# Two regrouped schedules in a transformer kernel: where the next batch's projections stand among the attention work, and how two chained layer norms get their roots

## The chip, the cores and the metric

The kernel runs on one core of a Trainium2 chip. The metric is the device time of one execution in microseconds (us). A core has five engines, each with a queue of its own that it works off in order: TensorE (PE, matmuls and transposes), VectorE (DVE), ScalarE (ACT), GpSimd (POOL) and SyncE (SP, which issues DMAs). They wait for each other by semaphores.

## What is computed

`x` holds 8 batches of 512 tokens with 128 features. The reference is a chain of residual blocks:

```python
x = x + 0.5 * _L0_ffn_ref(_layernorm(x), ...)     # top-1 of 8 experts
x = x + _L0_attn_ref(_layernorm(x), ...)          # 6 layers, windowed attention (125 back) and feed-forward
x = x + 0.5 * _L0_ffn_ref(_layernorm(x), ...)     # the same experts again
x = x + 0.5 * _L1_ffn_ref(_layernorm(x), ...)     # a causal block with a mixture of 8 experts
x = x + _L1_attn_ref(_layernorm(x), ...)          # a recurrence over 512 steps
x = x + 0.5 * _L1_ffn_ref(_layernorm(x), ...)     # the causal block again
```

Both blocks that follow a top-1 expert block start with a layer norm of their own, so after each of them two norms stand in a row: first the plain `_layernorm(x)`, then the norm of the block with its own scale `g` and shift `b`. The 6-layer block adds a position table (`pos_emb`) after that. In the 6 layers each head has 8 features and 16 heads; scores are taken against the last 125 positions.

## The kernel before, in words

`X` is the residual stream in on-chip memory, 32 tiles of 128 tokens (`TILES`), 4 of them to a batch (`TPB`). Phases are separated by barriers over all engines. Two places matter.

**The layer pipeline.** The 6 layers times 8 batches are 48 stages. A stage `s` has two units (`u = 2s + r`), one for each half of the heads, and a unit has four items `i` (one query tile each), each in two halves. The order of work on all engines is written out once, in `LayerPipeline`, and each engine walks the same list. In each half-item TensorE does a "bracket": score matmuls for an item five ahead (line 1210, `score`) and the turned scores of the present item (line 1220, `turned_score`), which ScalarE exponentiates (line 1759, `probs`). In the first half it then multiplies probabilities with values (line 1259, `values`). After that come the shared pieces that the list names for the place `(r, i, half)`: among them, for the next stage `n = s + 1`, the transposed rows (`zT`, line 1101), the key and query projections of both head halves (`k`, `q`, line 1143) and the value projection (`v`, line 1149), and for the present stages the turned maxima (`max0`, `max1`, line 1158), the turned sums (`od`, line 1165), the turned heads (`oT`, line 1101 too), feed-forward parts (lines 1190 and 1200) and so on.

TensorE's results go to two rings of PSUM banks: four D banks, which VectorE empties, and three A banks (4, 5, 7), which ScalarE empties. `ring_a` makes TensorE wait, before it writes the A ring's use number `n`, until ScalarE has done use `n - 3`. The numbers follow from the same written list. ScalarE empties a key projection with one activation (line 1732, plus a small one on line 1731 in two batches of a layer), a query projection with two (line 1723, one for each of two head interleavings). Besides, ScalarE applies norms (line 1777) and copies sums (line 1771) at fixed places: after the exponentials of `(r, 1, 0)` and before those of `(r, 1, 1)`. Scores of unit `2n` begin at the bracket of `(0, 3, 0)` of the stage before, because of the lead of five items; there TensorE waits for the keys and queries of stage `n` to be in place (`consumed_a`).

**The end of the top-1 expert phase** (`routed_experts`, run twice: `use` 0 before the layers, `use` 1 before the causal block). After the experts' rows are written out, GpSimd issues 32 indirect DMAs (line 1020, `gather`), four to a batch, that bring each token's row back into `Y`. VectorE adds them into `X` (line 2411) and takes mean and variance (lines 2030 and 2034). Then GpSimd computes reciprocal roots by Newton steps for 16 tiles at a time (`roots`): first that of the variance, then, from the variance and that root, in closed form, the root which the second norm needs (`r2`). VectorE scales with it once (line 2419), multiplies with the scale row (line 2429) and adds the shift (line 2430). For `use` 1 the first norm's output is needed too and is written by a scaling of its own. GpSimd's order is: gathers of batches 0 to 4, roots of batches 0 to 3, gathers of batches 5 to 7, roots of batches 4 to 7.

`rsqrt(n, at)` is the general helper on GpSimd: it waits for one VectorE batch of variances (`var_ready`), does the Newton chain (`newton_rows`, 14 small instructions, lines 866 to 884 in the kernel before) and signals `rstd_ready`. On VectorE `stats_of(src)` takes mean and variance of one batch, `applied(dst, src)` waits for `rstd_ready` and scales, `affine_by` multiplies with one row and adds another.

Of the kernel before, what the change touches and what calls it, by code (L numbers as in the profile page):

```python
# [20 lines left out]
ALU = mybir.AluOpType  # L21
# [4 lines left out]
BATCHES, TOKENS = 8, 512  # L26
# [172 lines left out]
class LayerPipeline:  # L199
# [59 lines left out]
    def shared(self, u, i, half):  # L259

        s, r = divmod(u, 2)
        at, uses = (r, i, half), []
        if (i, half) == (0, 0) and u < self.UNITS:
            uses.append(("D", "max1", u))
        if (i, half) == (3, 0) and u + 1 < self.UNITS:
            uses.append(("D", "max0", u + 1))
        if (i, half) == (2, 0) and 0 < u <= self.UNITS:
            uses.append(("D", "od", u - 1))
        n = s + 1
        if n < self.STAGES:  # L270
            uses += {(0, 0, 0): [("A", "zT", n)], (0, 0, 1): [("A", "k", n, 0)], (0, 1, 1): [("A", "q", n, 0)],
                     (0, 2, 1): [("A", "q", n, 1)], (1, 0, 1): [("A", "k", n, 1)],
                     (1, 1, 1): [("A", "v", n)]}.get(at, [])
        if at == (0, 3, 1) and 0 <= s - 1 < self.STAGES:
            uses.append(("A", "oT", s - 1))
        if at == (1, 2, 1) and 0 <= s - 2 < self.STAGES:
            uses.append(("A", "zT2", s - 2))
        if at == (1, 3, 1) and s % BATCHES == 2 and s // BATCHES + 1 < LAYERS:
            uses.append(("D", "prep", s // BATCHES + 1))
        if (r, i) == (0, 0) and 0 <= s - 3 < self.STAGES:  # L280
            uses.append(("D", "down", s - 3, half))
        return uses
# [37 lines left out]
class RoutedPhase:  # L320
# [9 lines left out]
    def __init__(self, sem):  # L330
        self.cleared = sem("s_cleared")
        self.consts = sem("s_consts")
        self.one_hot = sem("s_one_hot")
        self.counted = sem("s_counted")
        self.routed = sem("s_routed")
        self.scattered = sem("s_scattered")
        self.x_in = [sem(f"s_x_in{k}") for k in range(self.MOVES)]
        self.w_in = [sem(f"s_w_in{k}") for k in range(self.RING)]
        self.T_done = sem("s_T_done")
        self.T_ev = sem("s_T_ev")  # L340
        self.up_done = sem("s_up_done")
        self.gelu_done = sem("s_gelu_done")
        self.down_done = sem("s_down_done")
        self.y_ev = sem("s_y_ev")
        self.y_out = sem("s_y_out")
        self.g_in = [sem(f"s_g_in{b}") for b in range(BATCHES)]
        self.var_ready = sem("s_var_ready")
        self.rstd_ready = sem("s_rstd_ready")

    def tile(self, use, j):  # L350
        return SLOTS * use + j
# [41 lines left out]
def build(nc, d, out):  # L393
    ctx = ExitStack()
    with ctx:
# [405 lines left out]
        def _(pool):  # L801
# [61 lines left out]

            def newton_rows(n, at):

                chain.add(pool.tensor_scalar(nv[:, 0:n], mv[:, at:at + n, 1], EPS, None, ALU.add))
                chain.join()
                return root_of(n, rstd[:, at:at + n])

            def root_of(n, y):  # L870

                w, t = nv[:, 0:n], nt[:, 0:n]
                gate(pool)
                chain.add(pool.tensor_scalar(y.bitcast(I32), w.bitcast(I32), -0.5, MAGIC, ALU.mult, ALU.add))
                for k in range(3):
                    chain.join()
                    chain.link(pool.tensor_tensor(t, y, y, ALU.mult))
                    chain.add(pool.tensor_tensor(t, t, w, ALU.mult))
                    chain.join()
                    gate(pool)  # L880
                    chain.link(pool.tensor_scalar(t, t, -0.5, 1.5, ALU.mult, ALU.add))
                    if k < 2:
                        chain.add(pool.tensor_tensor(y, y, t, ALU.mult))
                return pool.tensor_tensor(y, y, t, ALU.mult)
# [126 lines left out]
            def routed_experts(use):  # L1011
# [9 lines left out]
                                                bass.IndirectOffsetOnAxis(ap=slot_of[:, t:t + 1], axis=0))\  # L1021
                            .then_inc(S1.g_in[b], 16)

                def roots(half):

                    n, at = TILES // 2, TILES // 2 * half
                    once, twice, t = rstd[:, at:at + n], r2[:, at:at + n], nt[:, 0:n]
                    pool.wait_ge(S1.var_ready, BATCHES * use + BATCHES // 2 * (half + 1))
                    chain.link(newton_rows(n, at))
                    chain.link(pool.tensor_tensor(t, once, once, ALU.mult))  # L1030
                    chain.link(pool.tensor_tensor(t, t, mv[:, at:at + n, 1], ALU.mult))
                    chain.link(pool.tensor_scalar(nv[:, 0:n], t, EPS, None, ALU.add))
                    chain.link(root_of(n, twice))
                    pool.tensor_tensor(twice, twice, once, ALU.mult).then_inc(S1.rstd_ready, 1)

                pool.wait_ge(S1.y_out, 16 * S1.MOVES * (use + 1))
                for b in range(5):
                    gather(b)
                roots(0)
                for b in range(5, BATCHES):  # L1040
                    gather(b)
                roots(1)

            for s in (cau.od_ev, cau.shared_ev):
                pool.sem_inc(s, START)
# [52 lines left out]
        def _(pe):  # L1098
# [5 lines left out]
            def layers():  # L1104
# [32 lines left out]

                def project(k, n, r):
                    bank = ring_a("qk"[k], n, r)
                    if r == 0:  # L1140
                        consumed_a("zT", n)
                        consumed_d("prep", n // BATCHES)
                    pe.matmul(ps[:, bank, :], wqks[n // BATCHES % 2][:, 2 * k + r, :], zT[0], start=True, stop=True)\  # L1143
                        .then_inc(L.a_done, 1)
# [79 lines left out]
                def bracket(u, i, half):  # L1224
# [5 lines left out]
                    if scored:  # L1230
                        if ahead % L.ITEMS == 0 and half == 0:
                            n, r = divmod(ahead // L.ITEMS, 2)
                            consumed_a("k", n, r)
                            consumed_a("q", n, r)
                        for g in gs:
                            score(ahead, g, 0, ring_d("S", ahead, g))
                    if u < L.UNITS:
# [783 lines left out]
        def _(dve):  # L2021
# [377 lines left out]
                        chain.link(m)  # L2399
                m.then_inc(S1.routed, 1)  # L2400

            def routed_experts(use):
                for g in range(S1.GROUPS):
                    dve.wait_ge(S1.down_done, S1.tile(use, TPB * (g + 1)))
                    dve.tensor_copy(XS[:, TPB * g:TPB * (g + 1), :],
                                    ps[:, 3 + g % 2, :].rearrange("p (i k) -> p i k", k=P)).then_inc(S1.y_ev, 1)

                def summed(b):
                    dve.wait_ge(S1.g_in[b], 16 * TPB * (use + 1))
                    for t in range(TPB * b, TPB * (b + 1)):  # L2410
                        chain.add(dve.scalar_tensor_tensor(out=X[:, t, :], in0=Y[:, t, :], scalar=r1[:, t:t + 1],
                                                           in1=X[:, t, :], op0=ALU.mult, op1=ALU.add))
                    chain.join()
                    norm_stats(lambda t: X[:, TPB * b + t, :], TPB, TPB * b, S1.var_ready)

                def scaled(dst, b, by):

                    for t in range(TPB * b, TPB * (b + 1)):
                        chain.add(dve.tensor_scalar(dst[:, t, :], X[:, t, :], mv[:, t, 0:1], by[:, t:t + 1],
                                                    ALU.subtract, ALU.mult))  # L2420

                def normed(b):
                    if use:
                        scaled(A, b, rstd)
                    dst, g, shift = (H, arow[:, 2, :], row(arow[:, 3, :])) if use else (A, crow[:, 0, :], pos[:])
                    scaled(dst, b, r2)
                    chain.join()
                    x = tiles(dst, b)
                    chain.link(dve.tensor_tensor(x, x, row(g), ALU.mult))
                    chain.add(dve.tensor_tensor(x, x, shift, ALU.add))  # L2430

                half = BATCHES // 2
                for b in range(half + 1):
                    summed(b)
                dve.wait_ge(S1.rstd_ready, 2 * use + 1)
                for b in range(half):
                    normed(b)
                for b in range(half + 1, BATCHES):
                    summed(b)
                dve.wait_ge(S1.rstd_ready, 2 * use + 2)  # L2440
                for b in range(half, BATCHES):
                    normed(b)
                chain.join()

            def expert_pre(v0, first):
                use = v0 // BATCHES
# [61 lines left out]
            barrier(dve, PH_MOE1)  # L2508

            chain.link(dve.tensor_tensor(pos[:], pos[:], row(arow[:, 1, :]), ALU.add))  # L2510
            chain.link(dve.tensor_tensor(pos[:], pos[:], row(crow[:, 1, :]), ALU.add))
            routed_experts(0)
            barrier(dve, PH_MOE1 + 1)
            barrier(dve, PH_INIT)
            layers()
            barrier(dve, PH_LAYERS)
            expert_pre(BATCHES, False)
            barrier(dve, PH_MOE2)
            routed_experts(1)
            barrier(dve, PH_MOE2 + 1)  # L2520

            def causal_block(use, ph):
# [193 lines left out]
```

## Time and profile before

| what | value |
|---|---|
| median of 3 runs | 5883.27 us (5880.53 to 5883.42) |
| profiled execution, its own time | 5883.27 us |
| its span, first to last instruction | 5881.5 us |
| busy: PE, DVE, ACT, POOL | 74%, 58%, 43%, 30% |
| mean granted TensorE clock | 0.864 |
| layer pipeline | about 309 to 2440 us |
| end of the first expert phase | about 234 to 309 us |
| end of the second expert phase | about 2723 to 2805 us |

The profile's page has the span in 40 slices of 147 us; digits are busy tenths. Timelines list instructions by their start; "x2" means that two of one kind were merged in a line, and the square bracket gives idle time before it and who ended it. A matmul in fp32 leaves two records. The ends of matmuls are modelled, so a PE wait is read from the distance between starts rather than from idle time. The profiled execution's own time is 1.8 us above its span and equals the median of the runs.

### The profile page before, as it was taken

What the parts mean: (1) busy time and instruction counts of PE and PEld (TensorE: products, weight loads), DVE (VectorE), ACT (ScalarE), POOL (GpSimd) and SP (SyncE); (2) the same over time, 40 slices, a digit from 0 to 9 for tenths busy, and PEclk for the clock granted to TensorE, in tenths of its full rate; (3) what the DMA queues carried; (4) which work ended last, traced back from release to release, by engine and by line L of the source; (5) the groups of instructions that cost most, each with busy time, mean ns of one, the idle gap of its engine ahead of it and who ended that gap; (6) DMA issues with size and microseconds to landing.
All of it is one profiled execution on the core that took longest, in us unless ns stands there. A gap on an engine that the chain in (4) does not pass through costs nothing.

```text
span 5881.5 us, 102363 instructions
## 1 busy us (share of the span) xinstructions
PE 4376.8 (74%) x33740; PEld 2643.4 (45%) x33740; DVE 3417.4 (58%) x15593; ACT 2531.8 (43%) x5084; POOL 1739.8 (30%) x3446
## 2 busy tenths in 40 slices
PE   3589999999999999744899899930000018998999
PEld 3455555555555555434344477610000004444776
DVE  2277777777777777322566312269999975662111
ACT  1256766766676776412355343320000004553333
POOL 3235666666666666523122100000000001221000
PEclk9789999999999999867899799965555558997999
DMA  4400000000000000033100000020000000000000
GB/s 133 119 10 2 5 7 2 10 2 5 7 2 10 2 5 2 1 106 102 30 2 2 3 1 0 0 99 0 0 0 0 0 12 1 2 2 1 1 0 15
DMA packets 118039, 103.12 MB, mean 18 GB/s; under 512 B 20496, under 2 KB 94512, under 8 KB 117168
## 3 DMA queue, kind: packets, MB, share of 16 engines
q1 hardware_dynamic: 113456, 88.61, 5.1%
q0 software_dynamic: 4096, 8.40, 0.5%
q8 instruction: 260, 4.26, 0.3%
q14 instruction: 227, 1.86, 0.1%
HBM read 74.82 MB, written 22.15 MB: 16 GB/s over the span
## 4 chain that ended last, share of the span: by engine, by line
PE 65%; DVE 19%; ACT 7%; issue 4%; POOL 3%; DMA 1%; SPq 0%; DVEq 0%; ACTq 0%; POOLq 0%; PEldq 0%
PE ps L1542 8%; PE ps L1532 8%; PE ps L1220 7%; PE ps L1210 6%; PE ps L1259 5%; PE ps L1416 4%; PE ps L1404 4%; PE ps L1190 3%; PE ps L1200 3%; PE ps L1143 3%; PE ps L1101 3%; DVE arena L2618 3%; DVE arena L2596 3%; ACT arena L1777 3%; PE ps L1445 2%
## 5 line engine op out<-in xcount | busy, mean ns | idle before, releaser
L2097 DVE CUSTOM_DVE_ANT_0 arena<-ps,mask_win 128x256 f32<-128x256 f32 (+1 forms) x3072 | 1011.0, 386 | 321.6 <-PE ps L1210 307.2
L1759 ACT ACTIVATE arena<-ps 128x512 f32<-128x512 f32 (+1 forms) x1536 | 754.3, 544 | 616.2 <-PE ps L1220 614.5
L1220 PE MATMUL ps<-arena 32*128 32x512 f32 (+1 forms) x3072 | 889.0, 589 | 16.1 <-ACT arena L1759 10.1
L1210 PE MATMUL ps<-arena 32*128 32x256 f32 (+1 forms) x6144 | 833.2, 381 | 0.7 <-DVE arena L2097 0.6
L1687 PE MATMUL ps<-arena,ones 128*128 128x342 f32 x16 | 9.0, 738 | 865.8 <-DVE arena L2632 862.4
L1542 PEld LDWEIGHTS ps<-w,arena 128*128 128x128 f32 x4096 | 535.2, 191 | 231.5 <-issue 229.4
L2269 DVE CUSTOM_DVE_ANT_0 arena<-ps,mask_cau 128x512 f32<-128x512 f32 (+3 forms) x1024 | 449.1, 488 | 306.0 <-PE ps L1404 276.4
L1210 PEld LDWEIGHTS ps<-arena 32*128 32x128 f32 x6144 | 494.5, 185 | 256.8 <-DVE arena L2097 78.6
L2316 DVE SCALAR_TENSOR_TENSOR X<-ps,C,X 128x128 f32 (+1 forms) x512 | 144.3, 344 | 773.1 <-PE ps L1542 773.0
L1924 ACT ACTIVATE arena<-ps,eb 128x512 f32<-128x512 f32 x512 | 351.8, 687 | 559.9 <-PE ps L1532 559.9
L901 POOL TENSOR_SCALAR_AFFINE_SELECT arena<-arena 128x1024 f32<-128x1024 f32 x384 | 419.8, 1093 | 476.8 <-ACT arena L1759 467.4
L1876 ACT ACTIVATE arena<-ps 128x512 f32<-128x512 f32 (+2 forms) x768 | 363.1, 526 | 439.1 <-PE ps L1416 439.1
L1542 PE MATMUL ps<-w,arena 128*128 128x128 f32 x4096 | 541.4, 275 | 0.0
L1532 PE MATMUL ps<-arena,w 128*128 128x512 f32 x1024 | 527.6, 598 | 2.3 <-ACT arena L1918 2.3
L1416 PE MATMUL ps<-arena 32*128 32x512 f32 (+2 forms) x1536 | 474.6, 602 | 33.3 <-ACT arena L1876 31.4
L1404 PE MATMUL ps<-arena 32*128 32x512 f32 (+3 forms) x2048 | 401.5, 497 | 22.2 <-DVE arena L2211 12.1
L1687 PEld LDWEIGHTS ps<-arena,ones 128*128 128x128 f32 x16 | 4.9, 319 | 869.7 <-DVE arena L2632 862.7
L957 POOL TENSOR_SCALAR_AFFINE_SELECT arena<-arena 128x512 f32<-128x512 f32 (+1 forms) x192 | 151.6, 789 | 752.1 <-ACT arena L1876 752.1
L1259 PE MATMUL ps<-arena 128*32 128x256 f32 (+1 forms) x6144 | 371.9, 360 | 0.0
L2012 ACT ACTIVATE arena<-arena 128x32 f32<-128x32 f32 x128 | 32.8, 256 | 786.1 <-DVE arena L2618 697.8
L1101 PE MATMUL ps<-ident,arena 128*128 128x128 f32 x1008 | 183.4, 312 | 228.0 <-DMA arena<-xs 119.3
L906 POOL TENSOR_SCALAR_AFFINE_SELECT arena<-arena 128x1040 f32<-128x1040 f32 (+1 forms) x384 | 341.8, 890 | 26.2
(317 smaller groups left out, 8051.0 us busy)
## 6 DMA issues: line engine op xcount, KB each, us to landing
w<-in_L_w_dram SPq DMA_DIRECT2D x160, 256.0 KB, 3.1
arena<-xs SPq DMA_DIRECT2D x10, 512.0 KB, 6.2
ys<-arena SPq DMA_DIRECT2D x10, 512.0 KB, 4.8
xs<-zero SPq DMA_DIRECT2D x1, 2560.0 KB, 11.2
w<-in_L_w_dram SPq DMA_DIRECT2D x1, 2048.0 KB
scr_k<-arena SPq DMA_DIRECT2D x8, 256.0 KB, 2.1
scr_v<-arena SPq DMA_DIRECT2D x8, 256.0 KB, 2.3
scr_f<-arena SPq DMA_DIRECT2D x8, 256.0 KB, 2.3
```

Of the source, the lines that this page charges most:

```text
L901: pool.affine_select(out=a, in_=a, compare_op=ALU.is_ge, fill=0.0, base=0, pattern=[[0, 8], [1, P]], channel_multiplier=-1).then_inc(L.mas ...
L1210: return pe.matmul(ps[:, bank, s.at(v):s.at(v) + s.kw], Q[p][r][rows, v, s.tile * P:(s.tile + 1) * P], K[p][r][rows, s.k0:s.k0 + s.kw], st ...
L1220: pe.matmul(ps[:, bank, 0:2 * t.w].rearrange("p (v q) -> p v q", q=t.w), K[p][r][rows, t.k0:t.k0 + P], Q[p][r][rows, 0:2, t.q0:t.q0 + t.w] ...
L1259: x = pe.matmul(ps[32 * g:32 * g + 32, L.SUMS, t.q0:t.q0 + t.w], Vx[p][:, t.block, at:at + 32], PTs[m % L.SLOTS][:, (2 * k + v) * t.w:(2 * ...
L1404: m = pe.matmul(ps[:, g, s.at(v):s.at(v) + s.kw], Q[p][r][rows, v, s.tile * P:(s.tile + 1) * P], K[p][r][rows, s.k0:s.k0 + s.kw], start=Tr ...
L1416: pe.matmul(ps[:, 4 + k % 2, 0:w].rearrange("p (v q) -> p v q", q=t.w), K[p][r][rows, t.k0:t.k0 + P], Q[p][r][rows, t.vs[0]:t.vs[-1] + 1, ...
L1532: pe.matmul(ps[:, c % 2, :], W1(e)[:, c * P:(c + 1) * P], zT[p], start=True, stop=True)\
L1542: m = pe.matmul(ps[:, 2 + (p * E + e) % 2, i * P:(i + 1) * P], hid[c % 2][:, i * P:(i + 1) * P], W2(e)[:, c, :], start=(c == 0 and i == 0) ...
L1759: act.activation(PTs[m % L.SLOTS][:, k * w:(k + 1) * w], bank[:, 0:w], exp, scale=-1.0)\
L1876: act.activation(PT[i % 2][:, k * w:(k + 1) * w], ps[:, 4 + k % 2, 0:w], exp, scale=-1.0)\
L2097: x = dve.tensor_tensor_reduce(out=seen, in0=bank[:, s.at(v):s.at(v) + s.kw], in1=mask, scale=1.0, scalar=NO_SCORE, op0=ALU.add, op1=ALU.m ...
L2269: m = dve.tensor_tensor_reduce(out=junk[:, g, s.at(v):s.at(v) + s.kw], in0=ps[:, g, s.at(v):s.at(v) + s.kw], in1=mask, scale=1.0, scalar=N ...
```

## The change

In the layer pipeline's list the places of four pieces for the next stage are changed, and with them the waits that the new order needs. In the expert phase, the closed form for the second root and its two semaphores go; instead a root is computed for each batch and each norm by `rsqrt`, the first norm's output is written and its statistics are taken from it, and the gathers of batches 3 to 7 are issued between the roots. The position table and the shift row are added one after the other instead of being added together ahead.

```diff
-            uses += {(0, 0, 0): [("A", "zT", n)], (0, 0, 1): [("A", "k", n, 0)], (0, 1, 1): [("A", "q", n, 0)],
-                     (0, 2, 1): [("A", "q", n, 1)], (1, 0, 1): [("A", "k", n, 1)],
+            uses += {(0, 0, 1): [("A", "zT", n)], (0, 1, 1): [("A", "q", n, 0)], (0, 2, 1): [("A", "k", n, 0)],
+                     (0, 3, 0): [("A", "q", n, 1)], (1, 0, 1): [("A", "k", n, 1)],
                      (1, 1, 1): [("A", "v", n)]}.get(at, [])
...
-                def roots(half):
...
                 pool.wait_ge(S1.y_out, 16 * S1.MOVES * (use + 1))
-                for b in range(5):
+                for b in range(3):
                     gather(b)
-                roots(0)
-                for b in range(5, BATCHES):
-                    gather(b)
-                roots(1)
+                for k in range(BATCHES + 1):
+                    if k < BATCHES:
+                        rsqrt(TPB, TPB * k)
+                    if k:
+                        rsqrt(TPB, TPB * (k - 1))
+                    if k + 3 < BATCHES:
+                        gather(k + 3)
...
-                    if r == 0:
+                    if k == 0 and r == 0:
                         consumed_a("zT", n)
                         consumed_d("prep", n // BATCHES)
...
                             consumed_a("k", n, r)
-                            consumed_a("q", n, r)
...
-            def routed_experts(use):
+            def routed_experts(use, first, second, last):
...
+                for k in range(BATCHES + 2):
+                    if k < BATCHES:
+                        dve.wait_ge(S1.g_in[k], 16 * TPB * (use + 1))
+                        for t in range(TPB * k, TPB * (k + 1)):
+                            chain.add(dve.scalar_tensor_tensor(out=X[:, t, :], in0=Y[:, t, :], scalar=r1[:, t:t + 1],
+                                                               in1=X[:, t, :], op0=ALU.mult, op1=ALU.add))
+                        chain.join()
+                        stats_of(X)(k)
+                    if 1 <= k <= BATCHES:
+                        applied(first, X)(k - 1)
+                        stats_of(first)(k - 1)
+                    if k >= 2:
+                        applied(second, first)(k - 2)
+                        last(k - 2)
...
-            chain.link(dve.tensor_tensor(pos[:], pos[:], row(crow[:, 1, :]), ALU.add))
-            routed_experts(0)
+            routed_experts(0, A, A, affine_by(A, crow, 0, pos[:]))
...
-            routed_experts(1)
+            routed_experts(1, A, H, affine_by(H, arow, 2))
```

## Rows read from the trace of the kernel before

**Rows 1.** The page's slices: PE busy tenths, granted clock in tenths.

```profile
PE   3589999999999999744899899930000018998999
PEclk9789999999999999867899799965555558997999
```

**Rows 2.** Busy us of each engine and granted clock in the layer pipeline.

```profile
309.00:2440.00 2131.00, 2112.45 (x19636) 1224.58 (x19640) 1510.76 (x7816) 1465.24 (x2868) 1280.02 (x2407) 0.99 0.02 5
```

**Rows 3.** Instruction groups of the pipeline: busy, mean ns, idle before by releaser.

```profile
L1759 ACT ACTIVATE arena<-ps 128x512 f32<-128x512 f32 (+1 forms) x1536 | 754.3, 544 | 616.2 <-PE ps L1220 614.5
```

**Rows 4.** PE timeline of one stage: start us, us, engine, line, count.

```profile
1507.01 0.48 PE L1210 MATMUL ps<-arena 32*128 32x256 f32 x2
...
1508.08 1.07 PE L1259 MATMUL ps<-arena 128*32 128x256 f32 x16
...
1519.52 0.70 PE L1210 MATMUL ps<-arena 32*128 32x256 f32 x4
...
1521.92 1.07 PE L1259 MATMUL ps<-arena 128*32 128x256 f32 x16
...
1524.58 1.12 PE L1143 MATMUL ps<-arena 128*128 128x512 f32 x2
1525.64 0.38 PE L1210 MATMUL ps<-arena 32*128 32x130 f32 x2
...
1527.82 0.38 PE L1210 MATMUL ps<-arena 32*128 32x130 f32 x2
...
1528.46 0.66 PE L1101 MATMUL ps<-ident,arena 128*128 128x128 f32 x4
1529.05 0.48 PE L1210 MATMUL ps<-arena 32*128 32x256 f32 x2
...
1530.32 1.07 PE L1259 MATMUL ps<-arena 128*32 128x256 f32 x16
```

**Rows 5.** ACT timeline of the same stage.

```profile
1513.91 0.69 ACT L1732 ACTIVATE arena<-ps,colk 128x512 f32<-128x512 f32 x1
...
1516.76 1.08 ACT L1759 ACTIVATE arena<-ps 128x512 f32<-128x512 f32 x2 [2.06 <-PE ps L1220]
...
1524.68 1.08 ACT L1759 ACTIVATE arena<-ps 128x512 f32<-128x512 f32 x2 [1.55 <-PE ps L1220]
1525.75 1.44 ACT L1723 ACTIVATE arena<-ps,qb,hmv 128x512 f32<-128x512 f32 x2
...
1528.56 0.66 ACT L1759 ACTIVATE arena<-ps 128x256 f32<-128x256 f32 x2 [0.82 <-PE ps L1220]
```

**Rows 6.** Timeline of the first expert phase's end, POOL and DVE.

```profile
234.32 0.98 POOL L1020 DMA_INDIRECT arena<-ys,arena  x1 [120.69 <-DMA ys<-arena]
...
258.08 0.95 POOL L1020 DMA_INDIRECT arena<-ys,arena  x1 [0.30 <-issue]
...
268.94 0.22 POOL L1034 TENSOR_TENSOR r<-r,rstd 128x16 f32<-128x16 f32 x1
269.20 1.16 DVE L2419 TENSOR_SCALAR arena<-X,mv,r 128x128 f32<-128x128 f32 x4 [5.86 <-POOL r L1034]
...
279.17 1.13 DVE L2411 SCALAR_TENSOR_TENSOR X<-arena,r,X 128x128 f32<-128x128 f32 x4
...
281.76 1.10 DVE L2411 SCALAR_TENSOR_TENSOR X<-arena,r,X 128x128 f32<-128x128 f32 x4
...
298.86 1.11 DVE L2419 TENSOR_SCALAR arena<-X,mv,r 128x128 f32<-128x128 f32 x4 [10.17 <-POOL r L1034]
...
308.17 0.69 DVE L2430 TENSOR_TENSOR arena<-arena,pos 128x512 f32<-128x512 f32 x1
```

**Rows 7.** Timeline of the second expert phase's end, first and last row.

```profile
2723.07 0.98 POOL L1020 DMA_INDIRECT arena<-ys,arena  x1 [120.87 <-DMA ys<-arena]
...
2803.87 0.69 DVE L2430 TENSOR_TENSOR arena<-arena,arow 128x512 f32<-128x512 f32 x1
```

**Rows 8.** One Newton chain of width 4 on POOL, first and next instruction.

```profile
1043.60 0.23 POOL L866 TENSOR_SCALAR nv<-mv 128x4 f32<-128x4 f32 x1
...
1047.96 0.20 POOL L916 TENSOR_TENSOR r<-mv,rstd 128x4 f32<-128x4 f32 x1
```

**Rows 9.** All gathers: min/median/max ns, first and last start.

```profile
L1020 POOL DMA_INDIRECT arena<-ys,arena x64: 940/944/1406, 234.3 to 2773.6; - x64
```

More of the change, by code:

```diff
@@ L346, in __init__ @@
         self.g_in = [sem(f"s_g_in{b}") for b in range(BATCHES)]
-        self.var_ready = sem("s_var_ready")
-        self.rstd_ready = sem("s_rstd_ready")
     def tile(self, use, j):
@@ L864, in newton_rows @@
             def newton_rows(n, at):
-                chain.add(pool.tensor_scalar(nv[:, 0:n], mv[:, at:at + n, 1], EPS, None, ALU.add))
+                w, t, y = nv[:, 0:n], nt[:, 0:n], rstd[:, at:at + n]
+                chain.add(pool.tensor_scalar(w, mv[:, at:at + n, 1], EPS, None, ALU.add))
                 chain.join()
-                return root_of(n, rstd[:, at:at + n])
-            def root_of(n, y):
-                w, t = nv[:, 0:n], nt[:, 0:n]
                 gate(pool)
@@ L1022, in gather @@
                             .then_inc(S1.g_in[b], 16)
-                def roots(half):
[L1026 to L1034, printed above, removed]
                 pool.wait_ge(S1.y_out, 16 * S1.MOVES * (use + 1))
-                for b in range(5):
+                for b in range(3):
                     gather(b)
-                roots(0)
-                for b in range(5, BATCHES):
-                    gather(b)
-                roots(1)
+                for k in range(BATCHES + 1):
[5 more added lines that the diff above has]
+                        gather(k + 3)
             for s in (cau.od_ev, cau.shared_ev):
@@ L2406, in routed_experts @@
                                     ps[:, 3 + g % 2, :].rearrange("p (i k) -> p i k", k=P)).then_inc(S1.y_ev, 1)
[L2408 to L2443, printed above, removed]
+                for k in range(BATCHES + 2):
[12 more added lines that the diff above has]
+                        last(k - 2)
```

## Prediction

> **What bounds the kernel now.** I read the page's slices first, to see which phases TensorE fills and which it does not; then the busy table and the instruction groups of the layer pipeline, to see who waits for whom there; then the timeline of one stage on PE and on ACT; then the timelines of the two expert-phase ends. The slices [rows 1] show PE at 9 tenths and more from slice 3 to slice 15, at full clock: that is the layer pipeline, and PE is its bound. The table says the same: 2112 of 2131 us busy at a granted clock of 0.99, with DVE at 71% and ACT at 69% [rows 2]. ACT's exponentials wait 616 us in all, nearly all of it for PE's turned scores [rows 3]. So ACT is quick but has no lead: it has nothing to do until PE hands over a bank, and whatever PE asks of it at once costs PE the whole round trip.
>
> That PE never shows as idle does not mean that it never waits, since matmul ends are modelled. The starts show it [rows 4]. A bracket that has all it needs takes 1508.08 - 1507.01 = 1.07 us before the value matmuls. The bracket at place (0,2,0) takes 1521.92 - 1519.52 = 2.40 us, since its bank waits for ACT, which does a norm and a copy between two pairs of exponentials there. The one at (1,0,0) takes 1530.32 - 1529.05 = 1.27 us, 0.20 us of it a wait for the exponentials that begin at 1528.56 and end at 1529.22 [rows 4, 5].
>
> The expert-phase ends are another matter: PE is idle, and POOL and DVE take turns. From the first gather to the last shift it is 308.17 + 0.69 - 234.32 = 74.5 us in the first [rows 6], 2803.87 + 0.69 - 2723.07 = 81.5 us in the second [rows 7]. A barrier follows each, so every microsecond there is one of the kernel's.
>
> **Part 1, the projections' places.** No instruction is added or removed. `zT` moves from (0,0,0) to (0,0,1), `k` of the first head half from (0,0,1) to (0,2,1), `q` of the second from (0,2,1) to (0,3,0). What counts is the distance from each piece to whoever needs it.
>
> `zT` to its first reader grows from one half-item to two; it was no wait before and is none after. I cost it at nothing; the 2.06 us that ACT is idle before place (0,1,0) [rows 5] cover the copy.
>
> `k` now stands directly ahead of the bracket of (0,3,0), which needs it; before, four half-items lay between. This is a new wait, with an empty distance. Take the matmul that stands in this place before, `q` at 1524.58. ACT starts on it at 1525.75, 1.17 us after its start, once the two exponentials of that half-item are done [rows 4, 5]. A key takes ACT 0.69 us [rows 5], and a released engine starts 0.04 to 0.05 us later (POOL ends at 269.16, DVE starts at 269.20 [rows 6]). So the next bracket starts 1.17 + 0.69 + 0.05 = 1.91 us after the key matmul, where it took 1525.64 - 1524.58 = 1.06 us. New wait: 0.85 us a stage. Behind it on PE stand all scores, turned scores, values and the rest, and DVE, ACT and POOL all live off those, so nothing fills it. Whether PE loses a little more for starting from empty no row shows: from 0 to about 0.3 us (it is a fraction of one 0.48 us score pair [rows 4]); I take 0, being nearest to the bracket after the wait at (0,2,0).
>
> `q` of the second half at (0,3,0) shares the A ring with what follows it: the order becomes turned 0, turned 1, `q`, turned 2, turned 3, `oT`. With three banks `oT` waits for `q` to be emptied. Before, `oT` waited for turned 1, long done. After: ACT starts 1.17 us after the `q` matmul's start, needs 1.44 us for its two activations, and lets PE go at 1.17 + 1.44 + 0.05 = 2.66 us. PE would be there after 1.06 us for the matmul and 1528.46 - 1527.82 = 0.64 us for the bracket of (0,3,1), thus at 1.70 us [rows 4, 5]. New wait: 0.96 us a stage. If the list gave `oT` a free bank after all it would be 0.
>
> Given back: the exponentials of (0,3,1) run right after `q`, during that wait, and end at 1.17 + 1.44 + 0.66 = 3.27 us, when `oT` (1529.05 - 1528.46 = 0.59 us) ends at 2.66 + 0.59 = 3.25. So the 0.20 us wait at (1,0,0) shrinks to about 0.05: 0.15 us back. The wait at (0,2,0) stays: ACT was idle for 2.06 us before the exponentials that start that chain [rows 5], so taking the key from ACT's queue ahead of it helps nobody.
>
> 47 stages have a next one: 47 x (0.85 + 0.96 - 0.15) = 47 x 1.66 = +78 us. Ends: without the ring wait 47 x 0.70 = +33; with 0.3 us of restart at both waits 47 x 2.26 = +106.
>
> **Part 2, the expert-phase ends.** Gone are four width-16 chains in two groups and a scaling; new are 16 width-4 chains in each phase. Since such a chain is fourteen small dependent instructions, its price hardly depends on width: one of width 4 takes 1047.96 - 1043.60 = 4.36 us from its first instruction to the next one after it [rows 8], and the pair of chains of width 16 took 268.94 + 0.22 - (258.08 + 0.95) = 10.1 us for four batches [rows 6], that is 2.5 us a batch against 8.72 now. A gather holds POOL (258.08 - 234.32)/19 = 1.25 us [rows 6].
>
> POOL is then the bound of the phase end: 32 x 1.25 + 16 x 4.36 = 40.0 + 69.8 = 109.8 us, if it never waits. Does it? DVE has for each batch: sum and statistics 2.59 us (279.17 to 281.76), apply 1.15 (1.11 and its gap), statistics about 1.3 of those 2.59, apply 1.15, and 0.72 (0.69 and its gap) for each whole-batch row operation, three in the first phase, two in the second [rows 6], thus 8.4 and 7.6 us, against POOL's 8.72 us a batch without gathers and 13.7 with them. DVE stands just below POOL. The roots that POOL takes up are asked for in DVE's order, each at least one step of POOL late, so POOL finds its statistics ready; in the first phase by 0.3 us only. The late gathers (3 to 7) land while POOL is still at earlier roots: the last is issued near 80 us and needed only by the eighth root. Behind the last root stand one apply and the row operations: 1.15 + 3 x 0.72 = 3.3 us, and 2.6 in the second.
>
> Twenty gathers of a phase now run beside DVE work. All gathers have a median of 0.944 us and a longest of 1.406 [rows 9], so the bounds are 0 and 20 x 0.46 = 9 us a phase; I take 2, since the median says that few are stretched.
>
> The Trainium skill (SBUF — State Buffer, "Who interferes with whom") speaks of an exclusive lock: while VectorE runs an instruction in a two-port mode, GpSimd can't write its descriptors and stands still until it ends. By that rule each of the 20 gathers could meet one apply; the sum would go to the upper bound, 9 us a phase. The longest gather, 1.406 us, shows that such a meeting occurs; the median shows that it is rare.
>
> First phase: 109.8 + 2 + 3.3 = 115.1, minus 74.5 = +40.6 us. Second: 109.8 + 2 + 2.6 = 114.4, minus 81.5 = +32.9 us; it gains less because its separate scaling goes. Together +73.5 us; ends +69 and +88. Joining the shift to the position table ahead of the phase saved nothing on the path then, and its return is in the three row operations.
>
> **Sum.** The profiled execution's own time of 5883.3 us (span 5881.5, and the same as the median) + 78 + 73.5 = 6035 us.
>
> **Rivals.**
> 1. *The pipeline swallows the new waits.* For it: ACT is 31% idle. Against: both new waits are round trips and not loads. If only the key's wait shows, 33 + 73.5 gives 5990 us; if none, 5957 us.
> 2. *The waits are dearer.* Restart costs at each wait and stretched gathers: 106 + 88 gives 6077 us. For it: DVE has only 0.3 us of slack in the first phase, and the trace shows no bare restart.
> 3. *Not slower.* The key copy leaves ACT's queue just ahead of the waits at (0,2,0) and (1,2,0). If ACT's load there were what makes PE wait, the first, 2.40 - 1.07 = 1.3 us [rows 4], and the second, taken to be as long, would go and no new one would come: 47 x 2.6 = -122, with +73.5 giving 5835 us. It decides from a gain of 73.5/47 = 1.56 us a stage. Against: the 2.06 us of idle ACT right ahead [rows 5].
> 4. *The clock falls.* The granted clock is 0.99 throughout the pipeline in spite of 1.3 us waits [rows 2, 4], the higher of the two levels (2.4 GHz). Should the two new waits bring it to 1.2 GHz for as long as the stretch of (0,3,0) and (0,3,1), 1529.05 - 1525.64 = 3.4 us a stage, the price is 47 x 3.4 = +160 us, 6195 us in all. The Trainium skill (TensorE: Matmul & The Clock Gate, "What's actually happening") says that the clock is halved when the array has been idle; the slices [rows 1] show 5 tenths where PE does nothing, and 9 in the pipeline.
>
> **How the numbers follow.** Forecast 0.74, its own range 6010 to 6065 us. Rival 1: 0.11. Rival 2: 0.11. Rival 3: 0.01. Rival 4: 0.02. Something outside these, near no change: 0.01. The range 5990 to 6078 takes in the ends of the two disputed terms; what lies outside is rival 1 in its full form, 3, 4 and a part of rival 2. A measurement of this kernel can't tell less than about 0.2% (12 us) from no change. Faster 0.01, same 0.01, slower 0.98.
>
> **What would show it.** In the profile after: PE starts on the bracket of (0,3,0) about 1.9 us after the key matmul's start, and on `oT` about 2.7 us after the `q` matmul's, with ACT named; the bracket at (0,2,0) still near 2.4 us; a stage longer by 1.66 us; layers near 2209 us. In the expert ends POOL without idle time from first gather to last root, some 110 us, DVE waiting for it, and 115 us in all. The prediction fails if PE passes either place unheld, or if POOL waits for DVE there.

## The result and the profile after

The changed kernel takes 6034.6 us (6033.0 to 6035.7, 4 runs) where the one before, in the same session, takes 5881.9 (5879.5 to 5883.4): a ratio of 1.026, interval 1.0242 to 1.0277, or 152.7 us more. 6035 us was forecast. The total came out, but not all of its terms did: the pipeline lost some 10 us less than forecast and the expert ends 12.7 us more. The profiled execution took 6036.6 us, its span 6034.9.

Where the profiled 153.4 us are, cut at the first gather of each expert end and at VectorE's first instruction of the phase behind it:

| stretch | before, us | after, us | difference | forecast |
|---|---|---|---|---|
| up to the first gather | 234.32 | 233.87 | -0.5 | 0 |
| first expert end, to the next phase | 75.67 | 123.27 | +47.6 | +40.6 |
| layers and second expert phase, to its first gather | 2413.08 | 2480.76 | +67.7 | +78 |
| second expert end, to the next phase | 82.15 | 120.74 | +38.6 | +32.9 |
| the rest | 3076.3 | 3076.3 | 0 | 0 |

**The pipeline.** The page's slices and the pipeline's window, the same views as [rows 1, 2]. The window's columns are its length and busy us of PE, PE's weight loads, DVE, ACT and POOL, then the granted clock:

```profile
PE   3469999999999999926399899960000017998999
...
PEclk9779999999999999958599889985555557997999
...
354.00:2485.00 2131.00, 2032.90 (x19120) 1182.35 (x19120) 1456.54 (x7655) 1426.07 (x2784) 1237.78 (x2327) 0.99 0.02 5
```

The clock is 0.99 in the pipeline as before, the higher of the two levels (2.4 GHz), though PE is busy for 2033 us of 2131 now and not for 2112. PE's waits between 400 and 2200 us (line waited at, releaser: us in total, times, longest), where before had only a line of 7.1 us for ACT's exponentials:

```profile
PE ps L1086 <- ACT arena L1707: 34.8, 39, 0.9
PE ps L1195 <- ACT arena L1716: 32.0, 39, 1.0
PE ps L1205 <- ACT arena L1743: 6.5, 38, 0.2
```

These are the two places named: `oT` (now line 1086) behind ACT's query copies (1707), and a bracket's scores (1195) behind its key copy (1716). Once a stage each, 0.9 and 0.8 us, and visible as PE idle time in the timeline of one stage, which answers to [rows 4]:

```profile
1514.97 0.70 PE L1195 MATMUL ps<-arena 32*128 32x256 f32 x4
...
1517.38 1.07 PE L1243 MATMUL ps<-arena 128*32 128x256 f32 x16
...
1520.03 1.13 PE L1128 MATMUL ps<-arena 128*128 128x512 f32 x2
1521.94 0.38 PE L1195 MATMUL ps<-arena 32*128 32x130 f32 x2 [0.78 <-ACT arena L1716]
...
1522.58 1.07 PE L1243 MATMUL ps<-arena 128*32 128x256 f32 x16
...
1523.86 1.02 PE L1128 MATMUL ps<-arena 128*128 128x512 f32 x2
1524.82 0.38 PE L1195 MATMUL ps<-arena 32*128 32x130 f32 x2
...
1526.42 0.66 PE L1086 MATMUL ps<-ident,arena 128*128 128x128 f32 x4 [0.89 <-ACT arena L1707]
1527.01 0.48 PE L1195 MATMUL ps<-arena 32*128 32x256 f32 x2
...
1528.08 1.07 PE L1243 MATMUL ps<-arena 128*32 128x256 f32 x16
```

And ACT in the same stretch, answering to [rows 5]:

```profile
1513.18 1.64 ACT L1761 ACTIVATE arena<-arena,r,rstd 128x128 f32<-128x128 f32 x4
...
1515.19 1.08 ACT L1743 ACTIVATE arena<-ps 128x512 f32<-128x512 f32 x2
...
1520.13 1.09 ACT L1743 ACTIVATE arena<-ps 128x512 f32<-128x512 f32 x2 [1.55 <-PE ps L1205]
1521.20 0.69 ACT L1716 ACTIVATE arena<-ps,colk 128x512 f32<-128x512 f32 x1
...
1524.92 1.45 ACT L1707 ACTIVATE arena<-ps,qb,hmv 128x512 f32<-128x512 f32 x2 [1.58 <-PE ps L1128]
```

From the key matmul to the next bracket it is 1521.94 - 1520.03 = 1.91 us, from the `q` matmul to `oT` 1526.42 - 1523.86 = 2.56 us. The bracket at (0,2,0) takes 1517.38 - 1514.97 = 2.41 us, as before.

**The expert ends.** POOL and DVE in the first end, answering to [rows 6]. The rows are the first gather, a later gather beside two row operations, the first instructions of two chains in a row, and the last ten microseconds:

```profile
233.87 0.98 POOL L1014 DMA_INDIRECT arena<-ys,arena  x1 [120.94 <-DMA ys<-arena]
...
311.57 0.69 DVE L2034 TENSOR_TENSOR arena<-arena,crow 128x512 f32<-128x512 f32 x1
311.81 1.27 POOL L1014 DMA_INDIRECT arena<-ys,arena  x1 [0.30 <-issue]
312.30 0.69 DVE L2035 TENSOR_TENSOR arena<-arena,crow 128x512 f32<-128x512 f32 x1
...
315.85 0.22 POOL L865 TENSOR_SCALAR nv<-mv 128x4 f32<-128x4 f32 x1
...
320.21 0.22 POOL L865 TENSOR_SCALAR nv<-mv 128x4 f32<-128x4 f32 x1
...
346.43 0.69 DVE L2034 TENSOR_TENSOR arena<-arena,crow 128x512 f32<-128x512 f32 x1
346.69 0.49 POOL L875 TENSOR_SCALAR nt<-nt 128x4 f32<-128x4 f32 x1 [0.20 <-POOL nt L872]
347.16 0.69 DVE L2035 TENSOR_TENSOR arena<-arena,crow 128x512 f32<-128x512 f32 x1
347.26 0.65 POOL L877 TENSOR_TENSOR rstd<-rstd,nt 128x4 f32<-128x4 f32 x1
347.88 0.69 DVE L2337 TENSOR_TENSOR arena<-arena,pos 128x512 f32<-128x512 f32 x1
347.98 0.65 POOL L871 TENSOR_TENSOR nt<-rstd 128x4 f32<-128x4 f32 x1
...
350.60 0.20 POOL L878 TENSOR_TENSOR rstd<-rstd,nt 128x4 f32<-128x4 f32 x1
350.94 1.11 DVE L2029 TENSOR_SCALAR arena<-arena,mv,rstd 128x128 f32<-128x128 f32 x4 [2.36 <-POOL rstd L878]
...
353.54 0.69 DVE L2337 TENSOR_TENSOR arena<-arena,pos 128x512 f32<-128x512 f32 x1
356.32 0.53 POOL L1044 MEMSET arena<- 128x512 f32 x1 [5.51 <-ACTq L611]
```

Two things are to be seen. GpSimd's small instructions take 0.20 us alone, but 0.49 to 0.65 us beside VectorE's row operations (lines 2034, 2035, 2337), and each ends just after the row operation does: 347.26 + 0.65 = 347.91 against 347.16 + 0.69 = 347.85. The gather of 1.27 us, where most take 0.94, also ends just behind a row operation: 313.08 against 312.99. And after the last root (350.80) GpSimd starts its next phase 5.51 us later, though VectorE was done at 354.23. In between stands the `drain` of the barrier (line 611; line 613 in the kernel before). Two barriers stand in a row there, so GpSimd has two records of it (shortest/median/longest ns, first and last start), and the long one is that of the first barrier. The changed kernel, then the kernel before:

```profile
L611 POOLq DRAIN  x2: 41/2758/5474, 350.6 to 357.0; - x2
```

```profile
L613 POOLq DRAIN  x2: 41/2766/5491, 298.6 to 309.8; - x2
```

So the drain takes 5.47 us in the changed kernel and took 5.49 us before. There it was over at 298.65 + 5.49 = 304.14, 4.7 us before VectorE was done at 308.86, and it was VectorE's end that the next phase followed within 0.31 us:

```profile
309.17 0.52 POOL L1059 MEMSET arena<- 128x512 f32 x1 [10.35 <-DVEq L613]
```

### The profile page after: what moved, and what is told of

It is laid out like the page before. It is cut to its first block, busy times and chain, and to the rows that moved or that the text cites. A ratio compares the mean times of both kernels' runs of the same rounds, so it can differ in the third digit from the quotient of the medians.

```text
span 6034.9 us, 103008 instructions
## 1 busy us (share of the span) xinstructions
PE 4362.9 (72%) x33740; PEld 2635.8 (44%) x33740; DVE 3432.6 (57%) x15760; ACT 2535.0 (42%) x5084; POOL 1812.3 (30%) x3770
## 3 DMA queue, kind: packets, MB, share of 16 engines
q14 instruction: 233, 1.91, 0.1%
## 4 chain that ended last, share of the span: by engine, by line
PE 62%; DVE 18%; ACT 9%; issue 5%; POOL 4%; DMA 1%; SPq 0%; POOLq 0%; DVEq 0%; ACTq 0%; PEldq 0%
PE ps L1526 8%; PE ps L1516 7%; PE ps L1205 6%; PE ps L1195 6%; PE ps L1243 5%; PE ps L1400 4%; PE ps L1388 4%; PE ps L1175 3%; PE ps L1086 3%; ACT arena L1743 3%; PE ps L1185 3%; DVE arena L2578 3%; DVE arena L2556 2%; ACT arena L1761 2%; PE ps L1429 2%
## 5 line engine op out<-in xcount | busy, mean ns | idle before, releaser
L1205 PE MATMUL ps<-arena 32*128 32x512 f32 (+1 forms) x3072 | 873.6, 589 | 16.6 <-ACT arena L1743 10.1
L1195 PE MATMUL ps<-arena 32*128 32x256 f32 (+1 forms) x6144 | 834.6, 381 | 39.8 <-ACT arena L1716 38.6
```

What stands on the lines that cost most here:

```text
L1195: return pe.matmul(ps[:, bank, s.at(v):s.at(v) + s.kw], Q[p][r][rows, v, s.tile * P:(s.tile + 1) * P], K[p][r][rows, s.k0:s.k0 + s.kw], st ...
L1205: pe.matmul(ps[:, bank, 0:2 * t.w].rearrange("p (v q) -> p v q", q=t.w), K[p][r][rows, t.k0:t.k0 + P], Q[p][r][rows, 0:2, t.q0:t.q0 + t.w] ...
```

## The experiments

Each is compared with the kernel before, run on the same chip in the same session (medians 5879.7 to 5882.5 us).

**The two parts by themselves.** `p_only` has the pipeline's new list and waits and the old expert ends, `x_only` the reverse.

```diff
 p_only:
-            uses += {(0, 0, 0): [("A", "zT", n)], (0, 0, 1): [("A", "k", n, 0)], (0, 1, 1): [("A", "q", n, 0)],
-                     (0, 2, 1): [("A", "q", n, 1)], (1, 0, 1): [("A", "k", n, 1)],
+            uses += {(0, 0, 1): [("A", "zT", n)], (0, 1, 1): [("A", "q", n, 0)], (0, 2, 1): [("A", "k", n, 0)],
+                     (0, 3, 0): [("A", "q", n, 1)], (1, 0, 1): [("A", "k", n, 1)],
```

> The changed order of the layer pipeline alone, expert ends as before. If the two parts add up, the pipeline gives what the distance between its first and last value projection grew by in the changed kernel, 2128.8 - 2059.3 = 69.5 us, so about 5882 + 70 = 5952 us. Rival: the expert ends' delays are part of it or are partly hidden, and the part alone is 153 us or below 50 us.

> The changed expert ends alone, pipeline order as before. Measured in the changed kernel's trace the ends take 120.4 and 117.6 us against 74.5 and 81.5 us, together 82 us more: about 5882 + 82 = 5964 us. My prediction had 73.5 us for it (5956 us). Rival: the rest of the kernel gives some back after the barriers, and it is below 5950 us.

`p_only`: 5951.3 us, ratio 1.0118 [1.0103, 1.0134], +69 us. `x_only`: 5970.6 us, ratio 1.0149 [1.0134, 1.0165], +88 us. Together 157 for the 153 of both at once, so the parts are independent within their intervals, some 9 us each. The pipeline is cheaper than forecast, the ends are dearer.

**One projection moved at a time.** `k_late` swaps the places of `k` (first half) and `q` (second half) and leaves the rest, but for the wait for `zT`, which the earlier `q` now needs too; `q_late` only moves `q`.

```diff
 k_late:
-            uses += {(0, 0, 0): [("A", "zT", n)], (0, 0, 1): [("A", "k", n, 0)], (0, 1, 1): [("A", "q", n, 0)],
-                     (0, 2, 1): [("A", "q", n, 1)], (1, 0, 1): [("A", "k", n, 1)],
+            uses += {(0, 0, 0): [("A", "zT", n)], (0, 0, 1): [("A", "q", n, 1)], (0, 1, 1): [("A", "q", n, 0)],
+                     (0, 2, 1): [("A", "k", n, 0)], (1, 0, 1): [("A", "k", n, 1)],
 q_late:
-                     (0, 2, 1): [("A", "q", n, 1)], (1, 0, 1): [("A", "k", n, 1)],
+                     (0, 3, 0): [("A", "q", n, 1)], (1, 0, 1): [("A", "k", n, 1)],
```

> Order before, but the key of the first head half and the query of the second change places: the key stands directly ahead of the bracket that needs it, no query stands ahead of oT. Round-trip theory: only the key's new wait shows, 0.85 us a stage less the 0.16 us by which the bracket at (0,3,0) was late before, 47 x 0.7 = +33 us, 5915 us. Rival (PE loses its lead once, whichever piece is late): nearly all of the 70 us. Rival (ACT's load decides): no change, since the load is the same.

> Order before, but the query of the second head half at (0,3,0). Round-trip theory: oT waits 0.96 us for the third bank; given back are 0.20 us at (1,0,0), 0.16 us at (0,3,0) and 0.1 us by which a projection behind a transpose is quicker, so 0.5 us a stage, +24 us, 5906 us. If the A ring did not hold oT: 0 or a gain of 10 to 20 us. Rival (lead lost once): nearly all of the 70 us.

`k_late`: 5915.7 us, ratio 1.0058 [1.0044, 1.0072], +33 us, as expected: the key's round trip less the 0.16 us below is 47 x 0.69 = 32, and PE waits for the key's copy 40 times between 400 and 2200 us and never for a query's. `q_late`: 5937.9 us, ratio 1.0089 [1.0075, 1.0103], +55 us, over twice what was expected. Its PE timeline at the places (0,2,1) to (0,3,1):

```profile
1508.07 0.48 PE L1210 MATMUL ps<-arena 32*128 32x256 f32 x2
...
1510.51 1.07 PE L1259 MATMUL ps<-arena 128*32 128x256 f32 x16
1511.51 0.44 PE L1158 MATMUL ps<-ident,arena 128*128 128x128 f32 x2
1511.79 1.02 PE L1143 MATMUL ps<-arena 128*128 128x512 f32 x2
1512.74 0.38 PE L1210 MATMUL ps<-arena 32*128 32x130 f32 x2
...
1514.35 0.65 PE L1101 MATMUL ps<-ident,arena 128*128 128x128 f32 x4 [0.90 <-ACT arena L1723]
```

The two brackets that now adjoin take 1510.51 - 1508.07 = 2.44 us up to the values; with `q` between them it was 2.93. Taking away a matmul of 1.06 us gave back 0.49, since the second bracket, as it seems, then waits for the banks that ACT has still to empty; the trace of `key_earlier` below names ACT there. In its new place the matmul costs 0.86 us, `oT` waits 0.96 (the `q` of this kernel waits there exactly as in the changed one), and 0.20 comes back at (1,0,0): 47 x (0.86 + 0.96 - 0.20 - 0.49) = +53.

**The key one place earlier.** `key_earlier` is `p_only` with `k` at (0,2,0).

```diff
-            uses += {(0, 0, 1): [("A", "zT", n)], (0, 1, 1): [("A", "q", n, 0)], (0, 2, 1): [("A", "k", n, 0)],
+            uses += {(0, 0, 1): [("A", "zT", n)], (0, 1, 1): [("A", "q", n, 0)], (0, 2, 0): [("A", "k", n, 0)],
```

> The kernel with the pipeline's new order alone (5951 us), with the key projection of the first head half one half-item earlier, at (0,2,0) instead of (0,2,1). Simple sum: the 0.85 us wait behind the key matmul goes and nothing else changes: 47 x 0.85 = 40 us less, 5911 us. Cover theory, from q_late: the matmul that stands ahead of the bracket of (0,3,0) was cover for the round trip of that bracket's A bank, and with none there the bracket waits for ScalarE anyway, so that only about 0.5 us is saved at one place and something like it is lost at the other: 5930 to 5951 us.

5933.8 us, ratio 1.0087 [1.0074, 1.0101]: 17.5 us below `p_only`, not 40. Its PE timeline at (0,2,1) and (0,3,0), with a wait for ACT's exponentials where the key's was:

```profile
1508.50 0.48 PE L1210 MATMUL ps<-arena 32*128 32x256 f32 x2
...
1510.32 0.48 PE L1220 MATMUL ps<-arena 32*128 32x256 f32 x1 [0.26 <-ACT arena L1758]
...
1510.95 1.07 PE L1258 MATMUL ps<-arena 128*32 128x256 f32 x16
```

The adjoining brackets take 1510.95 - 1508.50 = 2.45 us again. So this move saves 17.5/47 = 0.37 us a stage, and more than half of the key's 0.85 us would have been spent on a bank's round trip in any case.

**The row operations.** `no_rows` is `x_only` without the calls of the second norm's scale, shift and position add, which its output lacks.

```diff
                     if k >= 2:
                         applied(second, first)(k - 2)
-                        last(k - 2)
```

> The kernel with the new expert ends alone (5970.6 us), with the second norm's scale row, shift row and position add left out in both ends, so its output differs there. Theory: these whole-batch operations of VectorE (0.69 us each, two tensors read) are what stretches GpSimd's small instructions beside them from 0.20 to 0.49 to 0.65 us. Then the chains come back from 5.66 to about 4.4 us, no GpSimd instruction of a chain takes over 0.35 us, and the ends last about 110 to 112 us instead of 120 and 117: near 5956 us. Rival: the chains are long by themselves, and only what stands behind the last root goes, 2.2 and 1.5 us: near 5967 us.

5955.2 us, ratio 1.0125 [1.011, 1.0141]: 15.4 us below `x_only` (2.7 us of it is the difference between the kernels before in the two sessions; the profiled spans differ by 14.0). The gathers and the chain's multiplications of the first end, in `x_only` and then in `no_rows` (groups: busy us, mean ns of one | idle before):

```profile
L1014 POOL DMA_INDIRECT arena<-ys,arena x32 | 33.0, 1032 | 129.9 <-DMA ys<-arena 120.9 <-issue 8.9
L871 POOL TENSOR_TENSOR nt<-rstd 128x4 f32<-128x4 f32 x48 | 10.8, 226 | 3.9
```

```profile
L1014 POOL DMA_INDIRECT arena<-ys,arena x32 | 30.9, 964 | 129.6 <-DMA ys<-arena 120.7 <-issue 8.9
...
L871 POOL TENSOR_TENSOR nt<-rstd 128x4 f32<-128x4 f32 x48 | 9.5, 198 | 3.9
```

GpSimd's part of the end, first gather to last root, falls from 116.95 to 110.99 us in the first and from 114.95 to 110.74 in the second. The gathers that took 1.28 us in `x_only` take 0.96 here; those of 1.03 us, which run beside an apply alone, stay at 1.03. What follows in `no_rows`:

```profile
344.36 0.20 POOL L878 TENSOR_TENSOR rstd<-rstd,nt 128x4 f32<-128x4 f32 x1
344.69 1.26 DVE L2030 TENSOR_SCALAR arena<-arena,mv,rstd 128x128 f32<-128x128 f32 x4 [3.35 <-POOL rstd L878]
350.07 0.53 POOL L1044 MEMSET arena<- 128x512 f32 x1 [5.51 <-ACTq L611]
```

VectorE now ends 2 us sooner after the last root, and the next phase starts 5.51 us after GpSimd's last root all the same; at the second end it is 5.93 us in all three kernels. The drain takes 5.47 us in these kernels too. So the barrier behind these ends is set by GpSimd's drain, and nothing was saved behind the last root. From first gather to next phase the two ends are 5.97 and 4.22 us shorter, 10.2 of the 14.0 us between the two profiled spans; 1.2 us lie between the ends and 2.4 behind them, for which no cause was sought.

**Versions that are faster than both.** `apply_early` moves ScalarE's norm application (1.64 us from 1513.18 in the changed kernel; with a copy it keeps the exponentials away until 1515.19, ahead of the wait at (0,2,0)), and moves a root on GpSimd ahead with it. `roots_dve` gives the closed-form roots to VectorE and leaves GpSimd the gathers. `both_better` has both, `places` corrects two places.

```diff
 apply_early:
-                            if (i, half) == (1, 0):
+                            if (i, half) == (0, 1):
                                 kind, b = (1, s - 2) if r == 0 else (2, s - 3)
                                 if 0 <= b < L.STAGES:
                                     apply(kind, b)
 roots_dve:
-                for b in range(half + 1):
...
+                for b in range(4):
                     summed(b)
-                dve.wait_ge(S1.rstd_ready, 2 * use + 1)
...
+                roots(0)
+                summed(4)
+                normed(0)
...
 places, on top of both:
-                            if i == 1 and normed:
+                            if i == (1 if r else 2) and normed:
                                 affine(kind, b)
...
-                            if (i, half) == (0, 1):
+                            if (i, half) == ((0, 0) if r else (0, 1)):
```

> The kernel before, with ScalarE's norm application (1.64 us a unit) moved from behind the exponentials of item 1's first half to behind those of item 0's second half; the copy of sums stays. Theory: the 1.3 us that the brackets at (0,2,0) and (1,2,0) lose each is the time that ScalarE spends on the application between two pairs of exponentials; where it now stands ScalarE was idle for about 2 us, so most of both waits goes: brackets there near 1.1 to 1.3 us instead of 2.4, up to 2 x 1.2 x 48 = 115 us less, near 5770 to 5800 us. Rival 1: the root that the application needs isn't ready that early, and the wait only moves: 5882 or more. Rival 2: what holds those brackets is something else (as q_late showed for (0,3,0)), and the time stays within 0.2%.

> The kernel before, with the closed-form roots of the two expert ends computed on VectorE; GpSimd only issues the gathers. Theory: GpSimd's two pairs of chains (10.1 us each) leave the path of the gathers, and VectorE, idle for 5.9 and 10.2 us in wait for them, takes them up in shorter instructions: first end about 66.6 us instead of 74.5, second about 70 instead of 81.5, together -20 us, near 5863 us. Rival: VectorE's small dependent instructions cost as much as GpSimd's, and the row operations only move later: within 0.2%.

> Both of these edits in one kernel. If they are independent, the sum of the two: near 5882 - 100 - 20 = 5760 us. If apply_early gives nothing, as roots_dve.

> Both edits together (5835.1 us), with two places changed after the trace of apply_early: in the second unit of a stage ScalarE applies its norm one half-item earlier still, after the exponentials of (1,0,0), where it was idle for 2.3 us; in the first unit GpSimd's scale and shift of the rows (2.6 us) go behind the mask of item 2 instead of item 1, so that they don't hold up the mask that TensorE waits for at (1,0,0). Theory: the new wait of 0.77 us at (1,0,0) goes and so does the 1.1 us at (1,1,1) that took the place of the one at (1,2,0): 47 x 1.5 to 1.9 = 70 to 90 us less, 5745 to 5765 us. Rival: each wait turns up one place further on again, as it did before, and less than half of that comes: 5795 us or more.

| kernel | us | ratio to before |
|---|---|---|
| apply_early | 5848.2 | 0.9945 [0.9931, 0.9958] |
| roots_dve | 5868.2 | 0.9975 [0.9965, 0.9985] |
| both_better | 5835.1 | 0.9919 [0.9906, 0.9933] |
| places | 5750.0 | 0.9777 [0.9764, 0.979] |

`apply_early` gained 34 us and not 100. Distances between the value matmuls of one stage show why: (0,1,0) to (0,2,0) fell from 5.27 to 3.94 us, the whole wait; but (0,3,0) to (1,0,0) rose from 3.87 to 4.65, and the second unit gained 0.17 only. The new wait has a name in PE's waits (400 to 2200 us), first of `apply_early`, then of `places`:

```profile
PE ps L1261 <- POOL arena L906: 28.2, 40, 0.9
PE ps L1222 <- ACT arena L1761: 3.5, 11, 1.4
```

```profile
PE ps L1205 <- ACT arena L1744: 1.4, 1, 1.4
```

GpSimd's scale and shift of the rows (2.6 us) stood ahead of the mask that PE needs at (1,0,0), and in the second unit the application stood ahead of exponentials again. With one of them a place later and the other a place earlier these waits go: 85 us less than `both_better`, 47 x 1.8. `both_better` took 5835 us where the sum of the two expectations was 5760: its two gains, 34 and 14 us, do add up, and what was missing is what `apply_early` fell short by. `roots_dve` shortened the ends to 67.7 and 75.6 us from 74.5 and 81.5; 70 us had been expected of the second.

## Why the prediction was right, and where it wasn't

- **The key's wait** (0.85 us): right, 1.91 us from matmul to bracket. But it swallowed a wait of 0.16 us that the step didn't see. The bracket (0,3,0) took 1526.44 - 1525.64 = 0.80 us to its values before, and 1522.58 - 1521.94 = 0.64 after: its bank wait lay under the key's.
- **The wait of `oT`** (0.96 us): right. It was forecast 2.66 us behind the `q` matmul and is 2.56, since ACT had no exponentials to finish and took the query up 1524.92 - 1523.86 = 1.06 us after the matmul's start instead of 1.17. PE was there 0.10 us sooner too, as the matmul took 0.96 us and not 1.06; the wait is 1526.42 - (1524.82 + 0.64) = 0.96.
- **Given back** (0.15 us): 0.20, the whole wait at (1,0,0), as its bracket takes 1528.08 - 1527.01 = 1.07 us.
- **The sum of a stage**: +0.85 - 0.16 at the key, +0.86 for the matmul at (0,3,0), +0.96 - 0.20, and -0.90 at (0,0,0) and (0,0,1), which `k` left (8.57 us from the values of (0,0,0) to those of (0,1,0) before, 7.67 after): 1.41 us and not 1.66. In two stages of eight it is 1.58, as the key's wait is 0.18 us longer where ACT has the small second activation (line 1731 in the kernel before) ahead of it, and the first three stages lost 1.8 to 2.3 us. Between the first and the last value projection the sum is 69.5 us, 1.48 a stage; the rest of the stretch is 1.8 us shorter, for which no cause is known. Of the 0.25 us that the step had too much, 0.16 lay under the key's wait, 0.05 is the rest of the wait at (1,0,0), and 0.04 is what a matmul costs less in its new place than in its old one.
- **GpSimd as the bound of the expert ends**: right in kind. POOL never waits for DVE, and DVE waits for POOL. Mis-sized is 109.8 + 2 for its instructions: first gather to last root is 116.9 and 114.9 us. The chain's 4.36 us was right for a chain that VectorE leaves alone (320.21 - 315.85 = 4.36). What the step put at nothing is VectorE beside it: a chain of which one instruction meets an apply (0.31 us instead of 0.19) takes 4.48 us (330.60 to 335.08), and three chains of the first end, beside the row operations, take 5.6 to 5.9 us (the longest 324.69 to 330.60). In `no_rows` every chain takes at most 4.46 us, but for one of 4.7 that waits 0.5 us between two of its own instructions, as it does here. The 2 us for gathers were about right in size (33.0 us against 32 x 0.944 = 30.2: 2.8), but not in what causes them: a gather beside an apply alone takes 1.03 us, and those of 1.27 to 1.30 start beside one row operation and end behind the next. In the kernel before, the one of 1.406 us starts 0.10 us into a row operation and runs on beside applies, and its equal of 1.404 us runs beside a row operation and sums, with no apply; the prediction took the longest for a meeting with an apply.
- **Behind the last root** (3.3 and 2.6 us, and a barrier as before): wrong. The next phase starts 6.3 and 5.8 us after it, against 4.4 and 3.3 by the forecast. The step left out GpSimd's drain of 5.47 us, which 10 us of VectorE's work behind the last root had covered in the first end before; the 3.4 and 2.7 us that are left don't. This adds 1.9 + 2.5 us to the 5.1 + 3.1 of the point above: 12.6 of the 12.7 us.
- **Errors that cancelled**: -10.3 us in the layers' stretch, +12.7 at the ends, -0.5 ahead of them. That the total came out within 2 us was luck: it was closer than its terms deserved.
- **The rivals**: nothing was swallowed (1). The restart costs nothing that the trace shows (the bracket behind the key's wait takes 0.64 us, as the one of (0,3,1) did before), so the dear case (2) fell in the pipeline, though a part of it, GpSimd beside VectorE, came in the chains. Rival 3 fell: the bracket at (0,2,0) stayed at 2.41 us, and `apply_early` shows that it hung on the norm application and not on the key. Rival 4 fell: the clock stayed at 0.99.

The chain's stretch could have been expected ahead: VectorE's row operations read two tensors of on-chip memory, and GpSimd's chain reads it too. The Trainium skill (SBUF — State Buffer, "Who interferes with whom") says that a VectorE instruction with two inputs there contends with a GpSimd instruction that reads, and that the port pair they share is an exclusive lock. The trace agrees: 0.65 us instead of 0.20, ending 0.06 us behind the row operation. The prediction weighed the same section for the gathers alone.

## What to carry to other kernels

Put a piece of work where its consumer stands at least one round trip of the emptying engine behind it, and count what the piece covered in its old place too: a matmul between two brackets cost 0.49 us and not its own 1.06. When a wait is removed, look for the next one before counting the gain; two more moves of a place added 85 us to a gain of 34. Small dependent instructions on GpSimd cost by their number here, and more beside VectorE operations that read two tensors; and an engine's drain at a barrier (5.5 us on GpSimd here) is free only as long as another engine ends later.

## What the runs showed of the hardware

- GpSimd instructions of 0.20 us took 0.49 to 0.65 us beside VectorE instructions of 0.69 us that read two tensors; without those the same group took 0.198 on the mean. Issuing an indirect gather took 0.94 us alone, 1.03 beside an apply (one tensor read) and 1.27 to 1.30 beside these row operations; without them the last fell to 0.96.
- GpSimd's drain at the barrier behind both expert ends took 5.47 to 5.49 us and ended 5.3 us after GpSimd's last instruction, in the kernels before and after alike. In `roots_dve`, where that last instruction is a gather and not a root, it ended 5.3 us after it as well (273.35 + 0.99 = 274.34 against 259.40 + 20.23 = 279.63); behind a root chain in a phase without gathers it took 0.28 us (at 2635 us). These two phases are the only ones in which GpSimd issues indirect DMAs, and nowhere else in these kernels did GpSimd's drain take over 1.3 us. Why it takes that long isn't shown, and no run took it apart.
- Two PE waits of 0.8 and 0.9 us in a stage of 46 us left the granted clock at 0.99.
